# Two last-batch-but-one expert products issued whole and later, and the two layer norms at the ends restaged

## The edit

At the start, epsilon is added on VectorE instead of GpSimd; GpSimd clears both q_rows behind the power instead of one on either side of it; VectorE makes each of the four token tiles of xn by one operation with the mean and the inverse deviation as scalars; and TensorE transposes each tile behind its own semaphore count. The warm-up products ahead of it are 24 instead of 40. At the end the second layer norm of the last batch is restaged in the same way. The expert products e2a and e2b of batch 6 are issued whole at steps 2 and 9 of body 8, where their first halves stood at the last step of body 7 and at step 3.

```diff
--- before.py
+++ after.py
@@ -21,7 +21,7 @@
 LEAD = 31
 FIRST_TILES = 28
 CATCH_UP = 2
-WARM_FIRST, WARM_LAST, WARM_COPY = 40, 6, 2
+WARM_FIRST, WARM_LAST, WARM_COPY = 24, 6, 2
 WARM_LOADS, WARM_MAXIMA, WARM_SLOTS = 30, 2, 5
 GATE_STEPS = 17
 MIX_STEPS = 5
@@ -54,7 +54,7 @@
 SOON = {"e0a": 53, "e0b": 53, "e1a": 63, "e1b": 63}
 LAST_BODY = {"e2a": 2, "e2b": 9, "e3a": 20, "e3b": 22}
 
-FIRST_HALF = {"e2a": -1, "e2b": 3, "e3a": 13}
+FIRST_HALF = {"e3a": 13}
 
 LAST_BATCH = ("e1a", "e2a", "e3a", "e0a", "e0b", "e1b", "e2b", "e3b")
 
@@ -66,7 +66,7 @@
 VALUES_AT = (8, 11, 13, 20, 23, 26, 32, 35, 39, 43, 47, 50, 56, 59, 62, 66)
 PV_AT = {1: 2, 0: 35}
 STATS_AT, AGGR_AT = 8, 9
-STATS2_AT, AGGR2_AT, CENTRE2_AT = 18, 19, 20
+STATS2_AT, AGGR2_AT, VAR2_AT, NORM2_AT = 18, 19, 20, 21
 GATE_AT, GATE_EXP_AT = 33, 38
 POOL_ORDER = ("split1", "biases", "x_bias", "norm", "mix1", "split2", "norm2", "ksplit", "split3", "mix2", "qsplit",
               "split0", "mix3", "mix0")
@@ -254,7 +254,7 @@
-        dve_centred = sem("dve_centred")
+        xn_first, xn2_last = sem("xn_first"), sem("xn2_last")
         xn_ready = sem("xn_ready")
         qk_split = [sem("q_split"), sem("k_split")]
         rows_low, rows_high = sem("rows_low"), sem("rows_high")
@@ -515,13 +515,11 @@
                 pool.tensor_tensor(xn2[:, :, :], x1_centred[:, :, :], per_token(rstd2[:, :]), ALU.mult)\
                     .then_inc(xn2_ready, 1)
 
-            pool.memset(q_rows[0][:, :, :].bitcast(F32), 0.0).then_inc(q_cleared, 1)
             pool.wait_ge(pool_setup, POOL_SETUP)
-            pool.wait_ge(ln1, 2)
-            pool.tensor_tensor(var_eps[:, 0:QT], mean_var[:, 0:QT, 1], eps[:, :], ALU.add).then_inc(pool_ln1, 1)
             pool.wait_ge(pool_ln1, 1)
             pool.tensor_tensor(rstd[:, 0:QT], var_eps[:, 0:QT], neg_half[:, :], ALU.pow).then_inc(pool_ln1, 1)
-            pool.memset(q_rows[1][:, :, :].bitcast(F32), 0.0).then_inc(q_cleared, 1)
+            for i in range(2):
+                pool.memset(q_rows[i][:, :, :].bitcast(F32), 0.0).then_inc(q_cleared, 1)
             pool.memset(k_rows[1][:, :, :].bitcast(F32), BF16_ONES).then_inc(k_cleared[1], 1)
             taken(pool, "q", 0)
             split_qk(pool, 0, 0, qk_full[:, 0, :], qk_rest)
@@ -557,13 +555,11 @@
                                                b_o_all.unsqueeze(1).to_broadcast([P, QT, P]), ALU.add)\
                                 .then_inc(xb_ready, 1)
                         elif name == "norm2" and b == B - 1:
-                            pool.wait_ge(ln2, 2 * B)
-                            pool.tensor_tensor(var_eps2[:, :], mean_var2[:, :, 1], eps[:, :], ALU.add)\
-                                .then_inc(ln2_centred, 1)
                             pool.wait_ge(ln2_centred, 3 * B - 2)
                             pool.tensor_tensor(rstd2[:, :], var_eps2[:, :], neg_half[:, :], ALU.pow)\
                                 .then_inc(ln2_centred, 2)
-                            pool.wait_ge(xn2_ready, B)
+
+                            pool.wait_ge(xn2_last, QT)
                         elif name == "norm2":
                             normalise2(b)
                     b = body - 1 if name == "mix0" else body - 2
@@ -683,12 +679,11 @@
                 statistics(0)
                 aggregate(0)
                 dve.wait_ge(ln1, 2)
-                V.tensor_tensor(x_centred[:, :, :], x_all[:, 0:QT, :], per_token(mean_var[:, 0:QT, 0]),
-                                ALU.subtract).then_inc(dve_centred, 1)
-                dve.wait_ge(dve_centred, 1)
+                V.tensor_scalar(var_eps[:, 0:QT], mean_var[:, 0:QT, 1], EPS, None, ALU.add).then_inc(pool_ln1, 1)
                 dve.wait_ge(pool_ln1, 2)
-                V.tensor_tensor(xn[:, :, :], x_centred[:, :, :], per_token(rstd[:, 0:QT]), ALU.mult)\
-                    .then_inc(xn_ready, 1)
+                for t in range(QT):
+                    V.tensor_scalar(xn[:, t, :], x_all[:, t, :], mean_var[:, t, 0:1], rstd[:, t:t + 1],
+                                    ALU.subtract, ALU.mult).then_inc(xn_first, 1)
 
             def take_max(u):
                 n, idx = u // 16, u % 16
@@ -856,15 +851,15 @@
                             for t in range(QT):
                                 last = V.bn_aggr(mean_var2[:, t, :], stats2[:, t, :])
                             last.then_inc(ln2, 1)
-                        if s == CENTRE2_AT and b == B - 1:
+                        if s == VAR2_AT and b == B - 1:
                             dve.wait_ge(ln2, 2 * B)
-                            V.tensor_tensor(x1_centred[:, :, :], x1[:, b % 2, :, :], per_token(mean_var2[:, :, 0]),
-                                            ALU.subtract).then_inc(dve_centred, 1)
-                        if s == CENTRE2_AT + 1 and b == B - 1:
-                            dve.wait_ge(dve_centred, 2)
+                            V.tensor_scalar(var_eps2[:, :], mean_var2[:, :, 1], EPS, None, ALU.add)\
+                                .then_inc(ln2_centred, 1)
+                        if s == NORM2_AT and b == B - 1:
                             dve.wait_ge(ln2_centred, 3 * B)
-                            V.tensor_tensor(xn2[:, :, :], x1_centred[:, :, :], per_token(rstd2[:, :]), ALU.mult)\
-                                .then_inc(xn2_ready, 1)
+                            for t in range(QT):
+                                V.tensor_scalar(xn2[:, t, :], x1[:, b % 2, t, :], mean_var2[:, t, 0:1],
+                                                rstd2[:, t:t + 1], ALU.subtract, ALU.mult).then_inc(xn2_last, 1)
                     for name, b in tasks_at(body, s):
                         if (name, b) in d_at and not summed_last(name, b):
                             take_task(b, name)
@@ -979,8 +974,10 @@
                     for t in range(QT):
                         last = T_.transpose(rows[:, P * t:P * t + P], max_parts[:, g % 2, t, :], identity_bf[:, :])
                 elif name == "xn_t":
-                    pe.wait_ge(xn_ready, b + 1)
+                    wait(pe, xn_ready, b)
                     for t in range(QT):
+                        if b == 0:
+                            pe.wait_ge(xn_first, t + 1)
                         last = T_.transpose(bank[:, P * t:P * t + P], xn[:, t, :], identity[:, :])
                 elif name in ("q", "k"):
                     if name == "q" and b == 0:
@@ -1009,8 +1006,11 @@
                         last = T_.matmul(bank[:, P * t:P * t + P], ctx_t[:, P * t:P * t + P], w_o_t,
                                          start=True, stop=True)
                 elif name == "xn2_t":
-                    pe.wait_ge(xn2_ready, b + 1)
+                    if b < B - 1:
+                        pe.wait_ge(xn2_ready, b + 1)
                     for t in range(QT):
+                        if b == B - 1:
+                            pe.wait_ge(xn2_last, t + 1)
                         last = T_.transpose(bank[:, P * t:P * t + P], xn2[:, t, :], identity[:, :])
                 elif name == "logits":
                     taken(pe, "xn2_t", b)
```

## The computation

```python
x = x + attn(layernorm(x), w_q, s_q, b_q, w_k, ..., w_o, s_o, b_o)
x = x + ffn(layernorm(x), gate_w, gate_b, expert_w, expert_b)

def layernorm(x, eps=1e-05):
    return (x - mean(x)) / sqrt(var(x) + eps)

# attn: q, k, v = x @ w.T * s + b; softmax(q k.T / sqrt(8)) v for each head; then w_o
# ffn: gate softmax over 10, top 2, weights of the true experts renormalised to combine_w
expert_out = einsum('td,edh->teh', x, expert_w) + expert_b[None, :, :]
out = einsum('te,teh->th', combine_w, expert_out)
```

## Where the time went without the edit

| what | value |
|---|---|
| time, median of 3 runs (lowest, highest) | 483.09 us (482.77, 483.12) |
| the profiled execution: its own time, its span | 481.47 us, 479.7 us |
| busy share: PE, DVE, ACT, POOL | 95%, 87%, 70%, 56% |
| DVE, first xn (L690) | starts at 6.81 us, takes 0.69 |
| PE, transposes of it (L984) | start at 7.88 us, 0.60 busy |
| PE, first score product (L910) | starts at 18.50 us; next DVE reduction (L699) at 18.93 |
| DVE, 36 reductions (L699) from 18.93 | 21.61 us busy, without a gap |
| POOL, second power (L564) | starts at 461.95 us, takes 1.03 |
| PE, last xn2 transposes (L1014) | start at 463.92 us, 0.63 busy |
| DVE, y_last (L758) | 470.48 to 477.15 us |
| last store (L410) | issued at 477.25 us |

### Profiler output for the unedited kernel

One profiled execution on the slowest core, in us unless ns is written; L12 is line 12 of the kernel. 1 busy time (PEld: TensorE's weight loads), 2 busy tenths in 40 slices (PEclk: granted clock), 3 DMA queues, 4 the chain that ended last, 5 costly groups with the idle time before them and its releaser, 6 DMA issues.

```text
span 479.7 us, 8641 instructions
## 1 busy us (share of the span) xinstructions
PE 454.3 (95%) x2888; PEld 153.4 (32%) x2888; DVE 416.2 (87%) x898; ACT 338.1 (70%) x649; POOL 267.7 (56%) x428
## 2 busy tenths in 40 slices
PE   6999999999999989998999989999999999999985
PEld 5433222432233322432233322432233322332342
DVE  6599899989898999989899898989998999985257
ACT  3127989887788858786787877797687777787411
POOL 7759362364445954666737666559652438053544
PEclk9999999999999999999999999999999999999999
DMA  7402000200021002200021001300022000000001
GB/s 244 136 30 79 30 3 25 95 25 3 18 90 34 4 2 83 79 3 2 25 90 52 3 1 52 101 14 3 23 74 68 1 4 23 3 1 25 0 2 44
DMA packets 19498, 19.13 MB, mean 40 GB/s; under 512 B 3831, under 2 KB 17149, under 8 KB 19454
## 3 DMA queue, kind: packets, MB, share of 16 engines
q1 hardware_dynamic: 18654, 17.93, 11.2%
q10 hardware_dynamic: 800, 0.66, 0.4%
HBM read 2.97 MB, written 2.10 MB: 11 GB/s over the span
## 4 chain that ended last, share of the span: by engine, by line
PE 50%; DVE 17%; ACT 4%; issue 3%; POOL 1%; POOLq 0%; DVEq 0%
PE pv_bank L928 16%; PE a_bank L896 11%; DVE neg_max L699 9%; PE d_bank L1022 6%; PE d_bank L910 4%; ACT probs L638 4%; PE a_bank L1022 3%; PE d_bank L1009 2%; PE a_bank L989 2%; PE d_bank L1018 1%; DVE y_last L758 1%; PE d_bank L948 1%; DVE g L799 1%; PE a_bank L993 1%; PE a_bank L1003 1%
## 5 line engine op out<-in xcount | busy, mean ns | idle before, releaser
L699 DVE TENSOR_REDUCE neg_max<-d_bank 128x1 f32<-128x512 f32 x512 | 323.5, 679 | 30.0 <-PE d_bank L910 28.6
L638 ACT ACTIVATE probs<-a_bank 128x512 f32<-128x512 f32 x512 | 274.0, 597 | 57.7 <-PE a_bank L896 56.5
L910 PE MATMUL d_bank<-k_rows,q_rows 64*128 64x512 bf16 x512 | 162.3, 384 | 5.9 <-DVE neg_max L699 5.1
L896 PE MATMUL a_bank<-q_rows,k_rows 64*128 64x512 bf16 x512 | 157.1, 383 | 5.7 <-ACT probs L638 1.4
L928 PE MATMUL pv_bank<-probs,v_ones 128*32 128x512 f32 x1024 | 137.4, 608 | 0.0
L896 PEld LDWEIGHTS a_bank<-q_rows,k_rows 64*128 64x128 bf16 x512 | 37.1, 94 | 162.8 <-ACT probs L638 113.3
L458 POOL TENSOR_TENSOR max_parts<-neg_max,zeros 128x16 bf16<-128x16 f32 x32 | 7.1, 222 | 90.8 <-DVE neg_max L699 90.8
L494 POOL TENSOR_TENSOR sum<-prod 128x512 f32<-128x512 f32 x29 | 36.8, 1269 | 23.0 <-DVE prod L741 13.1
L910 PEld LDWEIGHTS d_bank<-k_rows,q_rows 64*128 64x128 bf16 x512 | 37.5, 93 | 27.8 <-DVE neg_max L699 25.5
L1022 PE MATMUL d_bank<-w_exp,xn_t 128*128 128x512 f32 x72 | 39.6, 638 | 0.0
L741 DVE TENSOR_TENSOR prod<-d_bank,combine_w 128x512 f32<-128x512 f32 x35 | 24.0, 686 | 16.9 <-PE d_bank L1022 14.5
(11 more groups left out here) (131 smaller groups left out, 501.5 us busy)
## 6 DMA issues: line engine op xcount, KB each, us to landing
q_rows<-qk_parts SPq DMA_DIRECT2D x96, 64.0 KB, 2.1
k_rows<-qk_parts SPq DMA_DIRECT2D x86, 64.0 KB, 2.1
x_all<-x SPq DMA_DIRECT2D x8, 256.0 KB, 5.9
layer_out<-y SPq DMA_DIRECT2D x7, 256.0 KB, 2.0
k_rows<-qk_parts ACTq DMA_DIRECT2D x10, 64.0 KB, 2.3
w_exp<-experts SPq DMA_DIRECT2D x1, 512.0 KB
q_rows<-max_rows SPq DMA_DIRECT2D x32, 16.0 KB
q_rows<-zero_rows SPq DMA_DIRECT2D x6, 64.0 KB
```

The source lines that it names most:

```text
L638: act.activation(probs[:, a % NPROBS, :], tile_of("st", a)[:, :], ACT.Exp).then_inc(a_done, 1)
L699: V.reduce_max(neg_max[:, n % 2, t, c:c + 1], tile_of("s", u)[:, :], AX_X, negate=True)\
L896: T_.matmul(tile_of("st", a)[:, :], k_rows[b % 2][strip, pair, keys], q_rows[b % 2][strip, pair, :], start=True, stop=True).then_inc(a_fil ...
L910: T_.matmul(tile_of("s", u)[:, :], q_rows[b % 2][strip, pair, queries], k_rows[b % 2][strip, pair, :], start=True, stop=True).then_inc(d_f ...
```

## Expected

It took VectorE's 36 gapless reductions behind the first score product to move with the start, and the end to lie on the chain of waits. Start 0.65 plus end 1.6 gave 2.25 us: 483.09 - 2.25 = 480.8 us, range 479.7 to 482.1.

## Measured

New time over old: 1.0105, so slower.

The changed kernel takes 487.21 us (median of 5 runs, 485.76 to 487.77) against 483.09 us: the ratio is 1.0105, 95% interval 1.0084 to 1.0126, so it is slower by about 5.1 us. The executions of the kernel before fall into two groups, near 481.3 and 483.2 us, so its median moves with the draw and the ratios over many runs are used from here on. The profiled execution of the changed kernel took 487.61 us, and its span is 485.8 us, 6.1 us above that of before.

A forecast was written before the change was run, and what follows sets the result against it.

The forecast's parts named there:

- Four scaled tiles, taken at about 0.22 each.: Start, first layer norm: four scaled tiles behind the power (near 4.95 us), about 0.22 us each, end near 6.95 us.
- the 0.72: End, last layer norm: epsilon on GpSimd cost 0.72 us and a hop; on VectorE about 0.25, saving 0.68.
- The transposed tile is complete about 1.2 us earlier: Start: earlier power and four scaled tiles ending near 6.95 us complete the transposed tile about 1.2 us earlier.
- 0.65 us arrive: Start: GpSimd, free near 11.3 us, splits q then instead of at 11.91, feeding the first score's row loads; 0.65 us gained.
- The way to slower: Start: TensorE idles 6.3 to 7 us, clock 1.2 GHz for some 4 us, 484.5 us; slower by over 0.2%: chance 0.04.
- 0.95 - 0.3 + 0.68 + 0.3 = 1.6 us: End: bias and half product save 0.95, whole e2b costs 0.3, epsilon saves 0.68, four tiles with transposes 0.3; sum 1.6 us.
- What the ends save should pass through whole.: Between the two ends order and instructions stay, so the ends' savings, together 2.25 us, should reach the total in full.

## Review

### Why the prediction was wrong

The main cause: in the changed kernel the first layer norm's four scaled tiles run beside three GpSimd memsets and wait for all of them, 5.86 us instead of about 1.1. Holding the memsets back until the tiles were done, and changing nothing else, took the kernel from 1.0105 to 0.998 times the time before, 6.0 us. The changed kernel measured 487.21 us where 480.8 had been predicted.

**"Four scaled tiles, taken at about 0.22 each."** This step failed. It took the duration from the statistics of such tiles and did not ask what GpSimd does meanwhile, although the same change puts all its memsets there. The first tile lasted 5.29 us, until 0.08 us behind the last memset. It is neither the form (four such tiles took 1.11 us with GpSimd quiet at the start, 1.12 at the end) nor the loads of x (383 GB/s beside the 1.11 us). Beside the same memsets one multiplication of two tensors over 128x512 took 0.69 us. The Trainium skill, SBUF — State Buffer, section "Who interferes with whom", names a mechanism: a `tensor_scalar` can run in a mode that takes the port pair that VectorE shares with GpSimd, and whichever of the two issues first holds that pair for the whole instruction while the other fully blocks. The trace agrees on the blocking, 5.29 us behind a memset issued 0.09 us earlier, and goes further: the tile was not let in between three back-to-back memsets of 1.82 us. That the tiles ran in that mode is not shown by itself.

The profile before held a hint of such coupling. The addition of epsilon to the same 128x4 elements took GpSimd 0.20 us at 5.39 us and in the seven later batches, but 0.71 at 461.10, where VectorE's subtraction ran from 461.06 to 461.75. The prediction saw the 0.72 and called it the price of GpSimd. Most of it coincides with VectorE's subtraction, and two more overlaps agree: beside the start's subtraction the same addition took 0.29 us in the kernel before with 24 warm-up products, and the power 1.33 us instead of 1.03 in the changed kernel with the two old operations. So it was mostly a wait for VectorE.

**"The transposed tile is complete about 1.2 us earlier", of which 0.65 us arrive.** It came 4.12 us later, and the first score 6.40. With the tiles unblocked it came 0.66 us earlier (copied at 7.86 instead of 8.52 us), but the first score still came 1.24 us later (19.74 instead of 18.50), for the reason of the next point. The path was wrong too. The prediction let the first score wait for GpSimd's split of q and the row loads behind it. In all eight profiled executions it started right behind TensorE's own row of products, transposes, q, k, v and thirty warm-up products. The thirty ran from 11.93 to 18.57 us with the first score at 18.50 in the kernel before, and from 13.17 to 19.81 us with the first score at 19.74 in the kernel with the memsets held back, although GpSimd split q 0.70 us later there. What TensorE loses in that row the first score loses in full.

**The way to slower: with 16 warm-up products fewer TensorE idles and gets only its lower clock of 1.2 GHz, for 2 us.** Slower as a whole was given 4%, and this way was set aside on the grant of 1.00 late in the kernel. The kernel before with this edit alone was 2.0 us slower (ratio 1.0041), with 3.61 us for the four passes of q and k instead of 1.96. So the 2 us that it named ahead of the first score were right (1.95), though not what it added in the warm-up products there, which took 6.64 us in both. Nor was its picture right: TensorE did not fall from its full rate, it had never reached it. All 24 products stood 0.107 us apart. With 40 of them the rate rose only at the very end: in the profiled execution of the kernel before only the last one stood 0.057 us behind the one ahead, and the transposes took 0.60 us, while with the end's part of the change alone all forty stood 0.107 apart and the transposes took 1.00. The Trainium skill, TensorE: Matmul & The Clock Gate, section "Wait — 56ns, not 53.3ns?", gives 106.7 ns start to start for 128 columns at 1.2 GHz and 55.6 at 2.4 GHz; the two measured spacings agree with these. The evidence against was weak as well: a grant of 1.00 is shown for the first 4 us of warm-up too, whose products stood 0.107 us apart.

In the changed kernel the two costs do not add: with 40 warm-up products restored it was still 1.0095 times the time before, and the intervals of 24 and 40 overlap. TensorE then idles 3.32 us ahead of the transposes and is granted 0.50 for q and k, which take 3.75 us with either warm-up. The memsets held back and the 40 products together were not run.

**End: "0.95 - 0.3 + 0.68 + 0.3 = 1.6 us".** The sum held: 1.55 us between first exponential and last store, and 1.4 us (ratio 0.9971) with the end's part alone. That is partly luck: two of its terms missed by 0.3 us each, in opposite directions. The 0.95 us ahead of the last value products is exact (the start of the last value products follows that of the ones before by 3.75 us instead of 4.70). The expert product e2b, now whole ahead of the context's second transposes, was counted as a loss of 0.3 and cost nothing: from the last value products to the start of the projection 5.65 us against 5.67. Epsilon on VectorE saved 0.59, where 0.68 was counted. The four scaled tiles with a transpose behind each saved 0.04, not 0.3: four scalings at 0.26 us pitch take 1.12 us where one wide operation took 0.69, and that ate the overlap.

**"What the ends save should pass through whole."** Nearly so, for losses: 6.40 us late at the first score, 7.69 at the first exponential and 6.77 at the last value products, where the end had given 0.95 back. The 1.3 us in between stands with a fall of the granted clock to 0.50 to 0.55 near 32 us. With the end's part alone, and so the start of the kernel before, the same fall cost the same 1.3 us; with the tiles unblocked it did not come. What brings it on, and whether the late start makes it likelier, stays open.

The account against the kernel before: blocked tiles 6.0 us and end -1.4 us, which leaves 0.5 us of the 5.1 measured for the shorter warm-up beside the blocked tiles and the earlier power; that rest is within the intervals. The 6.0 us come out twice: between the changed kernel and the one with the memsets held back, and between the changed kernel with 40 warm-up products and the kernel before with the end's part alone. With the memsets held back the parts add up as well: end -1.4, shorter warm-up 2.0, transposes 1.3 us earlier, together -0.7 where -1.0 was measured.

### What to carry to other kernels

Before an operation of VectorE is given a new form, look at what GpSimd runs in the same stretch: here a scaling of 128x128 tiles by per-partition scalars, SBUF to SBUF, waited for every memset, where one product of two tensors did not, and one wait that orders them took the 6.0 us back. A warm-up is measured by whether the products behind it run at full rate, so read their spacing in the trace before cutting it. Ask which engine's own row of work the next stage follows, before pricing a delay on another. And put no narrower operations in place of a wide one without counting their sum.

### What the runs showed of the hardware

- A VectorE scaling of 128x128 with two scalars per partition, SBUF to SBUF, took 0.33 to 0.35 us with GpSimd idle and 5.29 us when it started 0.09 us behind the first of three back-to-back GpSimd memsets (1.82 us each). The memsets were not slowed.
- Beside the same kind of memset a VectorE product of two tensors over 128x512 took its usual 0.69 us, a scaling of 128x1 by a constant 0.15 and a VectorE memset of 128x2624 its usual 2.25.
- The other direction: GpSimd's addition on 128x4 took 0.71 us instead of 0.20 while VectorE subtracted two SBUF tensors, and its power 1.33 instead of 1.03 us in the changed kernel with the two old operations, again beside that subtraction.
- Warm-up products of 128 columns stood 0.107 us apart, start to start, and then 0.056. The step came at 7.5 us with 80 of them and at 7.8 us with the 40 of the kernel before, and twice not at all within 40. The granted clock reads 1.00 throughout, and it reads 1.00 also for the slow q and k products behind 24 warm-up products and 5.0 us of idling. Behind 40 such products and 3.3 us of idling the same slow products are shown at 0.50. The spacing of the products tells the rate in both.
